# Top-k attention stage: who makes picks and mixture copies, and when border parts are multiplied

## What was changed

ScalarE makes all picks and copies every mixture out of PSUM; both were VectorE's, but for the last pick. A part is what one group gives to one sequence. The first part of sequence n + 1 (the one of the border group) is multiplied right behind the mixture of sequence n. The last group's leftover exponential and subtraction are done in two pieces (1000 and 500 elements). Nine identity products are put ahead of sequence 2's products and ten ahead of sequence 3's (nine before), in another bank and on other waits, and seven into the stage before. The second half of the queries is made behind the first scores.

```diff
--- before.py
+++ after.py
@@ -3128,7 +3128,7 @@
     HALVES = ((0, 8), (8, LC))
     with stage(nc, name, "keys_0", "keys_1", "tokens_0", "tokens_1", "set", "q", "q_kept", "scores", "best", "rest_0", "rest_1",
                "negmax", "exps", "best_summed", "rest_exps", "chosen", "inverse", "pick", "weights", "weights_kept", "mixed",
-               "mixed_kept", "last_chosen") as (block, s):
+               "mixed_kept", "last_rest", "last_chosen") as (block, s):
         keys, tokens = (s["keys_0"], s["keys_1"]), (s["tokens_0"], s["tokens_1"])
         rest_made = (s["rest_0"], s["rest_1"])
 
@@ -3205,47 +3205,56 @@
                                                 start=True, stop=True)
                 last.then_inc(s["scores"], 1)
 
-            def mix(i, b, first=False):
-                n = TB * i + b
-                if n == g.B - 1:
-
-                    pe.wait_ge(s["best_summed"], GROUPS)
-                    keep_busy(nc, g, 0, 9)
-                pe.wait_ge(s["pick"], done_picks(n))
-                if not first:
+            def product(n, part, halves=(0, 1)):
+                used = parts_of(n)
+                q, (_, _, _, _, group) = used[part]
+                if part == 0 and n > 0:
                     pe.wait_ge(s["mixed_kept"], n)
-                used = parts_of(n)
-                for q, (_, _, _, _, group) in used:
+                pe.wait_ge(s["pick"], q + 1)
+                for half in halves:
+                    lo, hi = HALVES[half]
                     if group == GROUPS - 1:
-                        pe.wait_ge(s["last_chosen"], 1)
+                        pe.wait_ge(s["last_chosen"], half + 1)
                     else:
                         pe.wait_ge(s["chosen"], group + 1)
-                    for half, (lo, hi) in enumerate(HALVES):
-                        for c in range(lo, hi):
-                            last = nc.tensor.matmul(g.ps[0:LP, 6 + half, (c - lo) * S:(c - lo) * S + S],
-                                                    kept_of(group)[:, c * LP:(c + 1) * LP], pick[:, q, :],
-                                                    start=(q == used[0][0] and c == lo), stop=(q == used[-1][0]),
-                                                    skip_group_check=True)
-                        if q == used[-1][0]:
-                            last.then_inc(s["weights"], 1)
+                    for c in range(lo, hi):
+                        last = nc.tensor.matmul(g.ps[0:LP, 6 + half, (c - lo) * S:(c - lo) * S + S],
+                                                kept_of(group)[:, c * LP:(c + 1) * LP], pick[:, q, :],
+                                                start=(part == 0 and c == lo), stop=(part == len(used) - 1),
+                                                skip_group_check=True)
+                    if part == len(used) - 1:
+                        last.then_inc(s["weights"], 1)
+
+            def mix(i, b):
+                n = TB * i + b
+                if n == g.B - 2:
+                    pe.wait_ge(s["best_summed"], groups_of(n).stop)
+                    keep_busy(nc, g, KJ, 9)
+                if n == g.B - 1:
+                    pe.wait_ge(s["best"], ROUNDS * GROUPS)
+                    keep_busy(nc, g, KJ, 10)
+                for part in range(1 if n > 0 else 0, len(parts_of(n))):
+                    product(n, part)
                 pe.wait_ge(tokens[b], 16 * i + 16)
                 pe.wait_ge(s["weights_kept"], 2 * n + 2)
                 for c in range(LC):
                     last = nc.tensor.matmul(g.ps[0:DC, 7, 256:256 + S], tok[:, b, c, 0:DC],
                                             weights[:, b, c, :], start=(c == 0), stop=(c == LC - 1))
                 last.then_inc(s["mixed"], 1)
+                if n + 1 < g.B:
+                    product(n + 1, 0)
 
             def unit(i, b, exists):
                 if exists(1):
                     for group in groups_of(TB * i + b + 1):
                         scores(i + b, 1 - b, group % G)
                 if exists(-1):
-                    mix(i - 1 + b, 1 - b, first=i == 0)
+                    mix(i - 1 + b, 1 - b)
 
             queries(0)
-            queries(1)
             pe.wait_ge(s["set"], 1)
             scores(0, 0, 0)
+            queries(1)
             scores(0, 0, 1)
             over_steps(units(unit))
             mix(g.T - 1, 1)
@@ -3296,8 +3305,20 @@
                 act.wait_ge(rest_made[r], ROUNDS * (TB * i + b) + ROUNDS)
                 nc.scalar.activation(best_exp[:, r, :], best[:, b, r, :, :].rearrange("p k e -> p (k e)"), ACT.Exp,
                                      bias=negmax[:, b, r:r + 1], accum_out=sums[:, b, r:r + 1]).then_inc(s["best_summed"], 1)
+                if n == GROUPS - 1:
+                    for lo, hi in HALVES:
+                        part = rest[:, b, r, lo * LP:hi * LP]
+                        nc.scalar.activation(part, part, ACT.Exp, bias=negmax[:, b, r:r + 1]).then_inc(s["last_rest"], 1)
+                    return
                 nc.scalar.activation(rest[:, b, r, :], rest[:, b, r, :], ACT.Exp,
                                      bias=negmax[:, b, r:r + 1]).then_inc(s["rest_exps"], 1)
+
+            def make_picks(n):
+                act.wait_ge(s["set"], 7)
+                act.wait_ge(s["inverse"], n + 1)
+                for q in range(done_picks(n - 1) if n else 0, done_picks(n)):
+                    out, ones, scale = pick_part(q)
+                    nc.scalar.mul(out, ones, scale).then_inc(s["pick"], 1)
 
             def keep_weights(i, b):
                 for half, (lo, hi) in enumerate(HALVES):
@@ -3305,11 +3326,18 @@
                     nc.scalar.copy(weights[:, b, lo:hi, :].rearrange("p c t -> p (c t)"),
                                    g.ps[0:LP, 6 + half, 0:(hi - lo) * S]).then_inc(s["weights_kept"], 1)
 
+            def keep_mixed(i, b):
+                n = TB * i + b
+                act.wait_ge(s["mixed"], n + 1)
+                nc.scalar.copy(g.sequence_of(mean_T, n)[0:DC, :], g.ps[0:DC, 7, 256:256 + S]).then_inc(s["mixed_kept"], 1)
+
             def unit(i, b, exists):
                 for group in groups_of(TB * i + b):
                     exponentials(i, b, group % G)
                 if exists(-1):
+                    make_picks(TB * i + b - 1)
                     keep_weights(i - 1 + b, 1 - b)
+                    keep_mixed(i - 1 + b, 1 - b)
                 for group in groups_of(TB * i + b):
                     rest_exponentials(i, b, group % G)
 
@@ -3319,11 +3347,9 @@
                 if n % 2 == 0:
                     nc.scalar.mul(tap_diag[:, n, :], g.ident[:], g.taps[:, m:m + 1])
             over_steps(units(unit))
-            act.wait_ge(s["inverse"], g.B)
-            for q in range(done_picks(g.B - 2), len(parts)):
-                out, ones, scale = pick_part(q)
-                nc.scalar.mul(out, ones, scale).then_inc(s["pick"], 1)
+            make_picks(g.B - 1)
             keep_weights(g.T - 1, 1)
+            keep_mixed(g.T - 1, 1)
 
         @block.vector
         def _(dve):
@@ -3360,33 +3386,17 @@
                 dve.wait_ge(s["best_summed"], groups_of(n).stop)
                 nc.vector.reciprocal(share[:, 0:both], sums[:, n % TB, 0:both]).then_inc(s["inverse"], 1)
 
-            def shares(i, b):
-                n = TB * i + b
-                share_of_sums(n)
-                dve.wait_ge(s["inverse"], n + 1)
-                if n == 0:
-                    dve.wait_ge(s["set"], 7)
-                for q in range(done_picks(n - 1) if n else 0, done_picks(n)):
-                    out, ones, scale = pick_part(q)
-                    nc.vector.tensor_scalar(out, ones, scale, None, ALU.mult).then_inc(s["pick"], 1)
-
-            def keep_mixed(i, b):
-                n = TB * i + b
-                dve.wait_ge(s["mixed"], n + 1)
-                nc.vector.tensor_copy(g.sequence_of(mean_T, n)[0:DC, :], g.ps[0:DC, 7, 256:256 + S])\
-                    .then_inc(s["mixed_kept"], 1)
-
             def unit(i, b, exists):
-                search(i, b, {0: lambda: shares(i - 1 + b, 1 - b), ROUNDS - 1: lambda: keep_mixed(i - 1 + b, 1 - b)}
-                       if exists(-1) else {})
+                search(i, b, {0: lambda: share_of_sums(TB * i + b - 1)} if exists(-1) else {})
 
             over_steps(units(unit))
             share_of_sums(g.B - 1)
             dve.wait_ge(s["exps"], GROUPS)
-            dve.wait_ge(s["rest_exps"], GROUPS)
-            nc.vector.tensor_tensor(kept_of(GROUPS - 1), kept_of(GROUPS - 1), rest[:, 1, 0, :], ALU.subtract)\
-                .then_inc(s["last_chosen"], 1)
-            keep_mixed(g.T - 1, 1)
+            for half, (lo, hi) in enumerate(HALVES):
+                dve.wait_ge(s["last_rest"], half + 1)
+                part = kept_of(GROUPS - 1)[:, lo * LP:hi * LP]
+                nc.vector.tensor_tensor(part, part, rest[:, 1, 0, lo * LP:hi * LP], ALU.subtract)\
+                    .then_inc(s["last_chosen"], 1)
 
 
```

(1 more changed line is left out.)

## What the kernel has to compute

```python
Q = (x_text @ Wq).reshape(Bb, Tt, H, DH)
K = (x_vision @ Wk).reshape(Bb, Gg, H, DH)
scores = jnp.einsum('bthd,bghd->bhtg', Q, K) / np.sqrt(DH).astype(np.float32)
scores = jnp.where(vision_mask[:, None, None, :], scores, -jnp.inf)
topv, topi = jax.lax.top_k(scores, K_TOP)
probs = jax.nn.softmax(topv, axis=-1)
...
attn = jnp.zeros_like(scores).at[bi, hi, ti, topi].set(probs)
attn_mean = attn.mean(axis=1)
```

## Where the time went without the edit

| What | Value |
|---|---|
| Time, median of 3 runs | 1855.38 us (1846.09 to 1902.53) |
| Profiled execution's own time | 1851.09 us |
| Its span, slowest core (core 6) | 1849.4 us |
| Spans of the 8 cores | 1829.8 to 1849.4 us |
| Busy, TensorE / VectorE / ScalarE / GpSimd | 1615.0 / 1215.2 / 1013.3 / 700.2 us |
| The top-k stage in the span | about 1486 to 1619.4 us |
| Search instructions in it (VectorE) | 28 of 1.72 us and 28 of 1.71 us |

### Its profile

The page is one execution under the profiler, slowest core; times in us unless marked ns, Lnnn a source line. Parts: engine busy times, 40 slices in busy tenths (PEclk is TensorE's granted clock), DMA queues, the critical chain, the costliest instruction groups (busy, mean ns, idle before and its releaser), DMA issues. The chain is left out here.

```text
span 1849.4 us, 40532 instructions; the slowest of 8 cores (1829.8 to 1849.4 us)
## 1 busy us (share of the span) xinstructions
PE 1615.0 (87%) x16290; PEld 1281.1 (69%) x16290; DVE 1215.2 (66%) x2568; ACT 1013.3 (55%) x1794; POOL 700.2 (38%) x638
## 2 busy tenths in 40 slices
PE   5999759998899989799999999999978756677887
PEld 2565537676789955599999999998857524643685
DVE  2777757754377766487888788788823469544473
ACT  2655336565678844387777777777633232112552
POOL 4185168863979844222231222222100232112310
PEclk9999879998999999899999999999988867698877
DMA  2000033311112000421222222122043020000200
GB/s 70 2 2 2 2 120 131 126 38 47 65 63 72 32 7 2 108 65 64 65 70 66 69 65 65 64 65 64 15 119 74 1 76 13 13 1 1 89 14 4
DMA packets 49172, 93.86 MB, mean 51 GB/s; under 512 B 12949, under 2 KB 31904, under 8 KB 48986
## 3 DMA queue, kind: packets, MB, share of 16 engines
q1 hardware_dynamic: 44122, 87.89, 14.9%
q10 hardware_dynamic: 4864, 3.38, 0.8%
HBM read 91.06 MB, written 0.20 MB: 49 GB/s over the span
## 5 line engine op out<-in xcount | busy, mean ns | idle before, releaser
L2573 ACT COPY x_sc<-ps 125x448 f32<-125x448 f32 x432 | 229.2, 533 | 151.9 <-PE ps L2433 128.5
L2465 PE MATMUL ps<-x_tok,x_sc 125*64 125x97 f32 x5184 | 264.3, 252 | 17.5 <-ACT x_sc L2578 16.9
L2641 DVE TENSOR_TENSOR x_sc<-x_sc,ps 125x896 f32<-125x896 f32 x216 | 218.8, 1083 | 70.4 <-PE ps L2446 70.4
L2465 PEld LDWEIGHTS ps<-x_tok,x_sc 125*64 125x64 f32 x5184 | 238.3, 140 | 25.4 <-issue 23.3
L2538 POOL TENSOR_TENSOR x_diag<-ident,x_negmax 112x448 fp32r<-112x448 f32 x36 | 33.6, 934 | 489.2 <-DVE x_negmax L2633 489.2
L2578 ACT ACTIVATE x_sc<-x_sc 125x896 f32<-125x896 f32 x216 | 190.5, 949 | 21.2 <-DVE x_sc L2641 21.0
L2431 PE MATMUL ps<-x_q_high,x_k_high 96*125 96x448 f32 x432 | 166.3, 385 | 4.4 <-DVE x_q_low L2616 2.5
L1828 POOL TENSOR_TENSOR f_h_low<-f_h,f_h_high 128x448 fp32r<-128x448 f32 x128 | 154.8, 1230 | 35.0 <-ACT f_h_high L1864 33.8
L2624 DVE TENSOR_TENSOR x_top<-x_top,x_sc 125x896 f32<-125x896 f32 x144 | 157.3, 1092 | 15.5 <-DVE x_top L2624 0.5
L2433 PE MATMUL ps<-x_q_high,x_k_low 96*125 96x448 f32 x432 | 159.5, 369 | 0.0
L2432 PE MATMUL ps<-x_q_low,x_k_high 96*125 96x448 f32 x432 | 159.4, 369 | 0.0
(11 more groups left out here) (577 smaller groups left out, 3709.2 us busy)
## 6 DMA issues: line engine op xcount, KB each, us to landing
x_tok<-in_ctx SPq DMA_DIRECT2D x36, 568.4 KB
x_kT<-in_ctxT SPq DMA_DIRECT2D x36, 562.5 KB, 4.2
x_raw<-in_ctx SPq DMA_DIRECT2D x32, 568.4 KB
f_gates<-gate_rows SPq DMA_DIRECT2D x8, 896.0 KB, 4.5
f_w<-in_L_ffn_ew SPq DMA_DIRECT2D x16, 256.0 KB, 6.5
f_raw<-in_L_ffn_WfcT SPq DMA_DIRECT2D x10, 256.0 KB, 3.7
f_raw<-in_L_ffn_WprojT SPq DMA_DIRECT2D x10, 256.0 KB, 5.0
x_top_tok<-in_ctx SPq DMA_DIRECT2D x4, 568.4 KB
```

The costliest lines, as they stand in the source:

```text
L2465: last = nc.tensor.matmul(mixed_of[side(j), k, 0:DC + 1], sc[:, n % 2, c, at:at + SIDE], tok[:, n % CONTEXTS, c, :], start=(c == 0 and k = ...
L2573: nc.scalar.copy(sc[:, n % 2, c, 0:R], g.ps[0:LP, c % RING, 0:R]).then_inc(s["copied"], 1)
L2641: nc.vector.tensor_tensor(part, part, under(g.ps[0:LP, SHIFTS, 0:R], CE), ALU.add).then_inc(s["shifted"], 1)
```

## Measured

Run time stayed within half a per cent, down by 0.44%.

The changed kernel took 1848.07 us, median of 20 runs (1833.04 to 2017.63), against 1856.83 us for the kernel before (20 runs). The ratio is 0.9956, with a 95% interval of 0.9934 to 0.9977: 8.2 us less, between 4 and 12. Disturbed runs, in which the cores of a die have a lower clock, are in the medians and ranges and not in the ratios.

A forecast was written before the change was run, and what follows sets the result against it. Only the top-k stage could move, bound by VectorE's unbroken searches and the tail behind them. Savings of 16 us (clock lifted) and 7 us (clock falls back) were weighted to 13, giving 1840 us, range 1829 to 1852.

The forecast's parts named there:

- The searches: Top-k stage, VectorE: taking the picks off it saves 3.85 us for the last set and 1.5 for two earlier sets.
- the second case: End of top-k stage: clock falls back between identity products and picks, sequence 2's products take 10.2 us; stage 7 us earlier.
- The first case: End of top-k stage: nine identity products lift the clock, the search's end is the limit, tail 10 to 11 us; 16 us earlier.
- ScalarE's copy ahead of the last exponential: End of top-k stage at low clock: ScalarE's new copy of sequence 2's mixture delays the last exponential; no separate size.
- The ten identity products and the early border part of sequence 3: End of top-k stage: ten identity products queue behind at low clock, unpriced; 24 instead of 48 last products take 2.7 us.
- The strongest way to the other side: Top-k stage and convolution behind: identity products meet a low clock and hold in-order engines, convolution loses its clock; about 1857 us.

## Afterwards

### Why the prediction was right in direction, and wrong in size and in parts of its mechanism

**The outcome.** The kernel became 8.2 us faster (0.44%), since the top-k stage became 10.5 us shorter in the median core. About 2.1 us of it are at its start, from the issue of its first key load to the first search instruction (6.84 to 4.77 us): seven identity products in the stage before put TensorE at full clock for the first queries and scores, and with the seven taken out the start took 7.87 us. Of the 2.1 us 0.8 are lost again at once, as VectorE waits 4.20 us and not 3.42 for the second group's scores.

The other 8.4 us lie between the first search instruction and the end, and the main cause is TensorE's queue in front of the last sequence. With no identity products in the stage at all, so that sequence 2's products and mixture run at half clock in all cores as they did before, sequence 2's mixture is copied 8.8 us sooner than in the kernel before (105.72 against 114.50 us from the first search instruction). Two things do that, here in core 0 of both kernels. The picks come from ScalarE (1.06 us for three, where VectorE needed 3.83), so the products start 3.7 us sooner (90.6 against 94.3 us); and 48 products stand there and not 72, since the border part was multiplied while TensorE had nothing else: 10.29 us against 15.37. Of the 8.8 us, the rest of the queue gives 2.5 back, as sequence 3's border part at half clock takes 5.29 us in it; and the identity products win 2.1 us in the median.

Neither part does it alone. With the picks alone moved, the ratio was 0.9989 (0.9962 to 1.0016). With no border part multiplied early, cores at half clock took 129.25 us from the first search instruction to the end, against 118.9 to 121.2 with the change, 120.9 to 122.2 with it but without identity products, and 127.2 before. With the picks back on VectorE such cores took 125.1 and 125.8. For cores at full clock the early parts bring nothing that shows. No run moves the mixture copies alone; halving the last subtraction shows nowhere, as the last products follow the identity products without a stop in both kernels. These parts are read from one profiled execution of each kernel.

**The searches: right in size, misread in worth.** I forecast that they end about 5.4 us sooner (3.85 us of picks beside GpSimd's subtraction, 1.5 for the earlier sets). They took 99.42 us and not 104.87. But the end of the search did not set the end of the stage: TensorE's queue did, before the change and after, and behind the last search instruction TensorE never stood for more than 0.6 us in either kernel. What the picks' move is worth is the earlier start of that queue. With the picks put back the searches took 106.55 us and the kernel the same time (ratio 0.9952 against 0.9956), but with the full clock for sequence 2's products in six cores and not two; at half clock it lost 4 to 7 us.

**The clock: the step that failed.** I weighted a case in which nine identity products lift the clock (16 us saved) against one in which it falls back (7 us) and came to 13; the 1840 us that I gave are even 15 below the 1855.38 us of the kernel before. The runs show the second case in six of eight cores, with tails (the time behind the last search instruction) of 19.5 to 21.3 us, where I had 20.3. The time is that of the slowest of eight cores, so a mean of the two cases was the wrong sum: the second case's 7 us was near the measured 8.2. The clock fell 2 us after a stop of 1.01 us between identity products and products, amid full work, where I had feared a stop of 2 us. The Trainium skill, TensorE: Matmul & The Clock Gate, Part 1, puts the fall down to idleness of the engine; here it came amid products, with no stop longer than 1.43 us in the 20 us before, and the measurement decides. The first case's size was off too: at full clock the tail is 14.0 us, not 10 to 11, since the sum left the queue out (the border part's 2.83 us and ten identity products' 2.32 stand ahead of the last products even then).

**ScalarE's copy ahead of the last exponential: wrong.** I named it among what holds the end when the clock is low. With the copy put behind, the exponentials started 4.3 us sooner and the tail was unchanged (21.20 against 21.21 us in a core at half clock, 14.10 against 14.0 at full).

**The ten identity products and the early border part of sequence 3: seen, not priced.** With that part put back behind the identity products the tail was 16.75 us, 2.7 shorter. At half clock the change pays 5.29 us for 24 products that cost 2.6 behind them.

**The start of the stage: left out.** The seven identity products and the new order were in the diff and in no term of the sum; they bring about 2.1 us to the first search instruction and 1.3 to the second.

**The strongest way to the other side** (low clock at both places, 1857 us) came half true: in six cores both blocks of identity products ran at half clock (3.7 to 3.9 and 4.2 to 4.4 us), but in no core was the stage longer than before (129.4 us at most, against 133.2 to 134.1). The median, 1848.07 us, lies within my range; the gain is about half of that forecast.

### What to carry to other kernels

When several engines pass work on in order, write down each engine's queue from the point of interest to the end, with its durations at either clock, before shortening one: with the picks alone moved the searches became 3 us shorter, with the picks put back into the changed kernel 7 us longer, and neither moved the time beyond its interval, the second by way of the clock. Work moved earlier is won only if something else filled its old place; 24 products moved from behind identity products to ahead of them cost 2.7 us. And where the slowest of eight cores is the metric, price the clock's bad case, not its mean.

### What the runs showed of the hardware

- One program, eight cores, two levels of clock at the same instruction: 48 products took 5.83 to 8.64 us in the changed kernel, and the time from the first search instruction to the end went from 113.4 to 121.2 us, mostly by that. The kernel before, with sequence 2's products and mixture at half clock in all cores, had 126.9 to 127.2. Identity products bought a better mean and a wider spread; without them it is 120.9 to 122.2.
- The clock fell under full load. In core 1 of the changed kernel it was at 0.50 from 1576 to 1596 us while TensorE stood still for no more than 0.6 us at a time. Without any identity products it stayed down for the whole end in all eight cores, 30 us in which TensorE stood for no more than 0.6 us at a time.
- What went before tells the cores apart. In the changed kernel and its four variants that keep the nine identity products and the early border parts of sequences 1 and 2, sequence 1's 48 products ran at half clock (10.17 us) in 17 of 40 cores; TensorE then had no stop ahead of the identity products, and sequence 2's 48 products took 5.3 to 6.0 us in 16 of the 17. In the 23 cores where sequence 1's had run at full clock (5.34 to 5.47 us), TensorE stood for 0.96 us or more ahead of the identity products, and sequence 2's took 7.7 to 10.3 us in all but one (5.45). Why sequence 1's products run at one clock or the other stays open.
- A VectorE pick of 0.25 us took 3.29 us beside a GpSimd subtraction; the search instructions beside such a subtraction kept their 1.71 to 1.72 us.
